# Rotary products over two banks on VectorE with the sums on GpSimd, and twelve weight pairs in the projection stage

### What does this kernel compute?

```python
# x: (2, 512, 1024). Self-attention, 16 heads of 64, rotary on q and k, causal
q, k = rotary(x @ Wq), rotary(x @ Wk)          # x*cos + swap_pairs(x)*sin
x = layernorm(x + softmax(mask(q @ k.T) / 8) @ (x @ Wv) @ Wo)
# product of fake-quantised x and ctx (1024 x 1024 per batch)
x = layernorm(x + fake_quant(x) @ fake_quant(ctx))
# feed-forward, 4-bit weights: W = NF4[codes] * absmax (blocks of 64), 1024 -> 2752 -> 1024
y1, y2 = x @ Wg + x @ ga @ gb, x @ Wu + x @ ua @ ub
h = relu(y1) * y2
x = layernorm(x + h @ Wd + h @ da @ db)
```

### What was edited?

- The six rotation operations on VectorE (four products, two sums, each on one bank) become two products over both banks, with cos and sin broadcast. The two sums go to GpSimd, between its scalings, in program order by step. A rotation now counts 4 on its semaphore, and TensorE may reuse the banks at 2.
- A_DUOS goes from 11 to 12, so that the feed-forward stage has 16 duos instead of 17. RUNS, for the v passes, goes from 3, 4, 4, 4 to 4, 5, 5, 4 steps. The offsets of the feed-forward stage are as before.

```diff
--- before.py
+++ after.py
@@ -48,7 +48,7 @@
 
 SPILL = 16
 RING = 20
-A_DUOS = 11
+A_DUOS = 12
 B_DUOS = 4
 X_DUOS = 1
 X_AHEAD = 2
@@ -236,7 +236,7 @@
 GROUPS = [("k", 0), ("q", 0), ("k", 1), ("q", 1), ("v", 0), ("v", 1)]
 PASSES = [(kind, half, part) for kind, half in GROUPS for part in range(2)]
 ROTATED = sum(kind != "v" for kind, _, _ in PASSES)
-RUNS = [3, 3, 1, 1, 4, 4, 1, 1, 3, 4, 4, 4]
+RUNS = [3, 3, 1, 1, 4, 4, 1, 1, 4, 5, 5, 4]
 UNITS = KT // 2
 SLOTS = 7
 STORE_AFTER = RING // 2 - 2
@@ -274,7 +274,7 @@
         head_set = sem("head_set")
         q_split = sem("q_split")
         block = ctx.enter_context(nc.Block())
-        PAIR_STEPS = 6
+        PAIR_STEPS = 4
 
         rotated = v[:, 2:4].rearrange("p s (e n) -> p s e n", e=2)
         rot_tmp = v[:, 1].rearrange("p (e n) -> p e n", e=2)
@@ -355,7 +355,18 @@
                     rows = slice(quarter * HALF, (quarter + 1) * HALF)
                     nc.gpsimd.memset(head_mask[rows, m:m + 1], float(quarter % 2 == m)).then_inc(head_set, 1)
             pool.wait_ge(head_set, 8)
-            deq.on_gpsimd(pool, 0, A_DUOS)
+
+            def rotated_sum(n):
+                wide = T if PASSES[n][0] == "q" else S
+                pool.wait_ge(rot_step, n * PAIR_STEPS + 2)
+                for e in range(2):
+                    to = rotated[:, n % 2, e, 0:wide]
+                    nc.gpsimd.tensor_tensor(to, to, rot_tmp[:, 1 - e, 0:wide], ALU.add).then_inc(rot_step, 1)
+
+            due = [(sum(RUNS[:n + 1]), rotated_sum, n) for n in range(ROTATED)]
+            due += [(duo * STEPS + 0.1, lambda duo: deq.on_gpsimd(pool, duo, duo + 1), duo) for duo in range(1, A_DUOS)]
+            for _, issue, n in sorted(due, key=lambda d: d[0]):
+                issue(n)
             wait_for_use(pool, [i for i in range(len(GROUPS) * UNITS) if i % SLOTS == SLOTS - 1][-1])
             for i in range(2):
                 pool.wait_ge(gathered[i], 16 * 4 * ROTATED // 2)
@@ -371,7 +382,7 @@
                 if n - 2 >= ROTATED:
                     pe.wait_ge(v_copied, 2 * (n - 2 - ROTATED + 1))
                 elif n >= 2:
-                    pe.wait_ge(rot_step, (n - 2) * PAIR_STEPS + 4)
+                    pe.wait_ge(rot_step, (n - 2) * PAIR_STEPS + 2)
                 if n == PASSES.index(("q", 0, 0)):
                     pe.wait_ge(own_landed, 16)
                 for u in range(UNITS):
@@ -405,22 +416,14 @@
                 kind, half, part = PASSES[n]
                 cs, wide = (cs_q, T) if kind == "q" else (cs_k, S)
                 done = n * PAIR_STEPS
-                even, odd = (acc[:, 2 * (n % 2) + e, 0:wide] for e in range(2))
-                to = [rotated[:, n % 2, e, 0:wide] for e in range(2)]
-                tmp = [rot_tmp[:, e, 0:wide] for e in range(2)]
-                cos, sin = cs[:, 0], cs[:, 1]
+                both = acc[:, 2 * (n % 2):2 * (n % 2) + 2, 0:wide]
+                cos, sin = (cs[:, i].unsqueeze(1).broadcast_to([P, 2, wide]) for i in range(2))
                 dve.wait_ge(acc_done, n + 1)
                 wait(dve, rot_step, done)
 
                 wait(dve, gathered[n % 2], 16 * 4 * (n // 2))
-                nc.vector.tensor_tensor(to[0], even, cos, ALU.mult).then_inc(rot_step, 1)
-                nc.vector.tensor_tensor(tmp[0], odd, sin, ALU.mult).then_inc(rot_step, 1)
-                nc.vector.tensor_tensor(to[1], odd, cos, ALU.mult).then_inc(rot_step, 1)
-                nc.vector.tensor_tensor(tmp[1], even, sin, ALU.mult).then_inc(rot_step, 1)
-                for e in range(2):
-
-                    dve.wait_ge(rot_step, done + 2 * (e + 1))
-                    nc.vector.tensor_tensor(to[e], to[e], tmp[e], ALU.add).then_inc(rot_step, 1)
+                nc.vector.tensor_tensor(rotated[:, n % 2, :, 0:wide], both, cos, ALU.mult).then_inc(rot_step, 1)
+                nc.vector.tensor_tensor(rot_tmp[:, :, 0:wide], both, sin, ALU.mult).then_inc(rot_step, 1)
 
             for stage in range(end_stage):
                 for n in range(ROTATED):
```

### What did one profiled run look like?

The page is one execution under the profiler, slowest core; times in us unless marked ns, Lnnn a source line. Parts: engine busy times, 40 slices in busy tenths (PEclk is TensorE's granted clock), DMA queues, the critical chain, the costliest instruction groups (busy, mean ns, idle before and its releaser), DMA issues. The chain is left out here.

```text
span 435.8 us, 3739 instructions; the slowest of 8 cores (425.2 to 435.8 us)
## 1 busy us (share of the span) xinstructions
PE 347.2 (80%) x1088; PEld 174.0 (40%) x1094; DVE 323.5 (74%) x387; ACT 294.3 (68%) x348; POOL 184.0 (42%) x106
## 2 busy tenths in 40 slices
PE   1999499979999847878678355959999979779493
PEld 0345454664444314544443123424444434245161
DVE  0448758898666759799992479887888789788844
ACT  1556347765878738487891143999899999999910
POOL 1032216323444438556850044445654565456520
PEclk9999699989999997899989866988999999999798
DMA  8999995798665589347474335769647465352001
GB/s 240 307 338 290 293 303 194 208 265 289 226 193 185 180 211 341 125 145 234 145 244 168 116 153 136 282 253 362 233 146 298 144 208 185 105 195 96 0 2 48
DMA packets 26644, 88.07 MB, mean 202 GB/s; under 512 B 3712, under 2 KB 4864, under 8 KB 26560
## 3 DMA queue, kind: packets, MB, share of 16 engines
q1 hardware_dynamic: 25472, 83.64, 59.7%
q10 hardware_dynamic: 1152, 4.19, 2.8%
HBM read 76.29 MB, written 8.91 MB: 196 GB/s over the span
## 5 line engine op out<-in xcount | busy, mean ns | idle before, releaser
L225 POOL TENSOR_TENSOR ring<-ring,scale_rows 128x1024 f32<-128x1024 f32 x65 | 153.0, 2375 | 202.2 <-DVE ring L199 141.5
L199 DVE SCALAR_TENSOR_TENSOR ring<-terms,ring 128x1024 f32<-128x1024 f32 x132 | 158.2, 1221 | 44.8 <-ACT terms L183 44.3
L183 ACT ACTIVATE terms<-code 128x1024 f32<-128x1024 int32 x132 | 134.3, 1020 | 33.4 <-DVE ring L199 31.0
L199 DVE SCALAR_TENSOR_TENSOR ring<-terms,code 128x1024 f32<-128x1024 f32 x66 | 78.5, 1216 | 21.1 <-ACT terms L183 20.8
L1003 PE MATMUL gu<-ring,x2T 128*128 128x512 f32 (+1 forms) x192 | 82.1, 582 | 5.7 <-ACT h L1089 2.9
L167 ACT ACTIVATE ring<-code 128x1024 f32<-128x1024 int32 x66 | 68.9, 1043 | 16.9 <-DMA code<-in_codes 16.9
L183 ACT ACTIVATE terms<-ring 128x1024 f32<-128x1024 f32 x66 | 66.3, 1019 | 13.7 <-DVE ring L199 13.4
L393 PE MATMUL qkv_acc<-x_all,w_qkv_slots 128*128 128x512 f32 x128 | 58.5, 619 | 9.9 <-DMA w_qkv_slots<-in_w_qkv 9.9
L1003 PEld LDWEIGHTS gu<-ring,x2T 128*128 128x128 f32 x192 | 37.0, 198 | 49.1 <-issue 42.7
L395 PE MATMUL qkv_acc<-w_qkv_slots,x_all 128*128 128x512 f32 x96 | 41.9, 592 | 0.0
L393 PEld LDWEIGHTS qkv_acc<-x_all,w_qkv_slots 128*128 128x128 f32 x128 | 25.2, 199 | 41.7 <-issue 31.0
(11 more groups left out here) (115 smaller groups left out, 309.9 us busy)
## 6 DMA issues: line engine op xcount, KB each, us to landing
code<-in_codes SPq DMA_DIRECT2D x58, 512.0 KB, 5.4
w_qkv_slots<-in_w_qkv SPq DMA_DIRECT2D x18, 512.0 KB, 8.8
spill<-ring SPq DMA_DIRECT2D x16, 512.0 KB, 7.1
late<-spill SPq DMA_DIRECT2D x16, 512.0 KB, 7.4
scale_rows<-in_scales SPq DMA_DIRECT2D x12, 512.0 KB, 6.4
ctx_raw<-in_ctx SPq DMA_DIRECT2D x8, 512.0 KB, 5.1
wo_slots<-in_w_o SPq DMA_DIRECT2D x8, 512.0 KB, 5.2
code<-in_codes ACTq DMA_DIRECT2D x8, 512.0 KB, 5.9
```

The source lines that it names most:

```text
L183: self.nc.scalar.activation(self.terms[:, p % 2], source, ACT.Prelu, scale=slope, bias=offset, alpha=below).then_inc(self.term_ready, 1)
L199: self.nc.vector.scalar_tensor_tensor(out=acc, in0=self.terms[:, p % 2], scalar=limit, in1=summand, op0=cut, op1=ALU.add).then_inc(self.st ...
L225: self.nc.gpsimd.tensor_tensor(acc, acc, rows, ALU.mult).then_inc(self.weight_ready, 1)
```

### What were the times without the change?

| what | value |
|---|---|
| busy, slowest core | PE 347.2 us (80%), DVE 323.5 (74%), ACT 294.3 (68%), POOL 184.0 (42%) |
| stretch 97 to 150 us | PE 53.00 of 53 us, ACT 41.03, DVE 38.93, POOL 24.52 |
| stretch 271 to 410 us | PE 118.78 of 139 us, ACT 129.13, DVE 117.07, POOL 72.43 |
| k rotation on DVE | 16 products of 0.68 us (starts 0.60 us apart), 8 sums, 6.9 us busy |
| q rotation on DVE | 16 products of 0.28 us, 8 sums, 4.6 us busy |
| first activation of a tile, ACT L167 | 1.04 us |
| scaling of a tile, POOL L225 | 2.37 us; the last one on DVE, L218, 2.35 us at 417.01 |
| last weight step of the projection stage on DVE | starts 149.11 us, takes 1.23 us |
| first operation of the attention stage | 151.82 us |

### What did the forecast say?

The prediction took the place of the last hidden chunk to set the kernel's end. Projection at -2 us and feed-forward at +0.8 gave about 1 us faster: 434.5 us, range 430 to 439.

### Did it help?

The kernel now needs 1.0% more time.

Measured: 440.97 us (439.69 to 449.65, four runs) against 436.51 us before. The ratio is 1.010 (95% interval 1.0059 to 1.0142), so the kernel became 1% slower, 6.5 us above the forecast of 434.5 us. The profiled execution took 441.01 us; its slowest core, core 6, spanned 439.2 us.

The account below looks back on a forecast made before the run.

Parts of the forecast that it names:

- Taking a duo out of the feed-forward stage brings nothing; 0.8 us later: Feed-forward stage: last hidden chunk stays behind step 47; the removed pair only filled TensorE's shadow; 0.8 us later.
- A duo takes 8.5 us, and six of them with three copies 54.3 us: Projection stage: six pairs of tiles need 6 x 8.5 + 3 x 1.1 = 54.3 us, ending at 155 if started at 100.6.
- The rotations come off VectorE, so the value stretch starts at about 95 us instead of 100.6: Projection stage: sums held VectorE 6.9 us (k passes) and 4.6 (q); without them, start about 95, end 149 to 150.
- TensorE's value passes end near 148 us: Projection stage: most of TensorE's 3.2 us wait for a rotation goes; its dense value passes end near 148, not 150.
- So the stage ends 1 to 2 us sooner, and attention is as before: Projection stage ends 1 to 2 us sooner; attention and cross unchanged.
- The way to the other side: the start stays at 100.6, the projection ends 4 us later, 441 us: Projection stage: sums wait behind GpSimd's scalings, delaying gathers and rotations; start stays 100.6, end 4 us later, kernel 441 us.

### Why was the prediction wrong?

The main cause of the measured 441.0 us is the twelfth duo (pair of weight tiles) in the projection stage: it lengthens that stage and takes nothing off the path of the last one. With the duo alone and the old rotation, cores at an undisturbed clock (a mean of 0.91 or more) had a median span of 437.6 us (only 4 spans) against 427.8 before. With the new rotation alone it was 425.0 (10 spans); with both, as changed, 434.9 (36 spans). The rotation gains 2.8 us, and with both the cores are 7.1 us slower; by these spans the duo costs about 10, a size that rests on four spans. The slowest core shows only 4.5 us of the loss; in the profiled execution of the kernel before, one core was 5.6 us slower than all its others.

The profiled cores show how. Medians over the eight cores: the first weight step behind the last rotation came at 100.8 us (100.3 before), so the new rotation had won nothing there, and from that step to the last value copy six duos took 52.2 us where five had taken 49.4, waiting for TensorE. That is 2.8 of the 3.2 us by which the last copy was later.

1. *Taking a duo out of the feed-forward stage brings nothing; 0.8 us later.* Right. The last hidden chunk stays at step 47 and came 140.8 us behind the gate rate (the start of that stage) instead of 139.7, 1.1 us later; the duo that is gone had been made in the shadow of TensorE's tail. With the places of chunks 2 to 5 moved one duo forward, the same stretch took 134.6 us on the four profiled cores at a clock of 0.96 or more: there the 6.2 us were to be had, and fixed offsets withheld them.

2. *A duo takes 8.5 us, and six of them with three copies 54.3 us.* The 8.5 us are right. The sum was 2.6 us too long: from the first step behind the last rotation to the last pair of value copies it was 51.7 us on every core (on core 6 from 102.52 to 154.22), as counted in the forecast. This error was to the safe side and hid part of the next one.

3. *The rotations come off VectorE, so the value stretch starts at about 95 us instead of 100.6.* This step failed. The first step behind the last rotation came at 97.1 to 103.7 us (median 100.8), and before, by the same count, at 98.1 to 101.9 (median 100.3). The two products of the last rotation began at 96.4 to 103.0 us (median 100.1), later than before (94.7 to 100.4, median 97.3). VectorE was ready 3 us earlier (93.3 us against 96.3 on core 6, so that the next weight step could have begun at 94), but the last rotation writes where the last k pass (pass 5, counted from 0) was rotated and must wait for that pass's gather: 4.8 to 8.6 us, where before it had waited at most 2.4. On that core it began at 101.84 us, behind a wait of 8.55; before, at 97.45, behind one of 1.17. The sums on GpSimd were not late: on core 6 the gather was issued at 90.1 us, against 90.6 before, and on the eight cores at 88.1 to 91.3, against 88.6 to 92.3. On core 6 it took until 101.7 to land, against 97.3, in a stretch in which the 16 DMA engines were taken up almost fully in both kernels (a share of 0.99 before and 1.01 after from 84 to 104 us). The forecast took the time from VectorE's busy column and didn't ask what the next wait was. Why it landed later with the engines as full as before stays open. How much of the final time this wait makes could not be measured either: with a third place for rotated tiles it vanished, but TensorE had a clock of 0.81 in the value passes on every profiled core of those kernels and hid the difference.

4. *TensorE's value passes end near 148 us.* Right: 148.2 on core 6 (median 146.8 over the cores), and with the rotation alone the last copy came at 145.6 to 147.7 us at full clock. With twelve duos this is no use, as TensorE then waits: on core 6 it stood idle for 7.7 us before attention.

5. *So the stage ends 1 to 2 us sooner, and attention is as before.* Wrong by the failed start and by a term that was missing. The last copy came 3.2 us later instead. The mask and the quantisation scales are issued behind the last duo's loads; attention waited for them and began 5.7 us behind the last copy instead of 0.9. With these loads issued earlier it began 1.2 us behind, but the first layer norm came no sooner (92.2 and 92.7 us behind the last copy, against 91.1 with the wait). So about 3 us went between the last copy and the layer norm (88.1 before), and the loads alone don't explain them. With the duo alone, two cores at full clock in the value passes took 88.7 and 89.7 us for this stretch, though attention waited for the loads there too, and the changed kernel in a later execution took 89.2 to 99.4, so even the 3 us aren't firm. A candidate is TensorE's clock: on core 6 it was 1.00 until 152 us, and 0.63 and 0.51 in the next 8 us, behind 7.7 us of idling; before, this stretch had 1.00, with TensorE idle for 1.4 us. That was only read, not tested.

6. *The way to the other side: the start stays at 100.6, the projection ends 4 us later, 441 us.* The time came out at 441, and the start did stay (100.8 us), but the agreement is partly luck. The mechanism named, sums queued behind scalings on GpSimd so that gathers are issued later, isn't what the rows show (they were issued as early as before and landed later); the last copy was 3.2 us later and not 4, and the rest came from places that it had at nothing. The range ended at 439 and left it out, although step 3 rested on nothing but the sum of busy time.

By stages, medians of the profiled cores: 6.5 us later at the first layer norm, 1.1 in the feed-forward stage, about 1.5 in TensorE's tail (20.9 us against 19.5). In the tail the cores differ: four took 22.0 to 23.0 us (core 6 23.0, at a clock of 0.73 from 410 to 432 us) and four 19.0 to 19.9, as before. Whether the change makes this part isn't shown.

### What carries over to other kernels?

Moving work between stages can pay only if the consumer's place moves with it: look for what is made behind the last consumer (it was in the shadow and is free where it stands), and for what pins the consumer. Count the receiving stage for each engine and take the longest: here TensorE was done at about 148 us, and ScalarE with VectorE went past it. Relieving an engine moves it only as far as its next wait, so read the buffer reuse and the DMA behind it before taking its busy time as a gain: here 3 us of earlier readiness ended in a wait of 4.8 to 8.6 us. Loads issued at the very end of a stage are timed by all that is put in ahead of them.

### What did the runs show of the hardware?

- A sum of 128x128 on VectorE took 0.28 us at best, and up to 2.43 us in the kernel before: the two at 97.58 us took 3.11 us together while GpSimd was scaling a tile (95.82 to 100.54). On GpSimd the same sums took 0.46 us on average. The Trainium skill (GPSIMD Engine Reference, Key points) says that GpSimd shares its SBUF interfaces with VectorE and contends with VectorE instructions that have two SBUF inputs; the trace agrees.
- The granted clock had a value of 0.81 for whole stretches, between the levels of 1.2 and 2.4 GHz, and it held for pairs of cores: with the rotation alone, cores 0 and 1 had 1.00 in the value passes and cores 2 and 3 of the same die 0.81. The Trainium skill (TensorE: Matmul & The Clock Gate, Seeing it yourself) names a third state of 13/16 of the full clock, 0.8125, for a whole die. The size agrees; in these runs it was set for pairs.
- At 0.81 TensorE sets the end of the projection stage, so eleven or twelve duos end it at the same time: 163.2 to 166.2 us with eleven and 163.7 to 168.4 with twelve and the old rotation. The same change costs or hides by the clock that is granted.
- Kernels with the third place for rotated tiles had none of 176 core spans at a mean clock of 0.91 or more; the kernel before had 42 of 424 beside them. Whether removing the last pause of TensorE has to do with it isn't known.
